# Spreading the divisors of three batches at the end of the attention

## The chip, the cores and the metric

The kernel runs on one core of one Trainium2 chip. The metric is the device time of one execution in microseconds. The core has TensorE (matrix products, results into the accumulator memory PSUM), VectorE, ScalarE and GpSimd for elementwise work, and SyncE, which here only issues DMAs. Each engine works through its own queue in order; semaphores tie the queues together.

## The reference

Eight batches of 512 tokens with 256 features go through four steps, each added to x with a gate (a tanh):

```
x = x + tanh(g_xattn[0]) * cross_attention(layernorm(x), ctx)      # 16 heads of 16
x = x + tanh(g_ffn[0])   * mixture_of_experts(layernorm(x))        # top 2 of 8
x = x + tanh(g_xattn[1]) * cross_attention(layernorm(x), ctx)      # the second one
x = x + tanh(g_ffn[1])   * fp8_linear(layernorm(x))                # one scale for the whole tensor
```

In the attention each head computes `softmax(q k^T) v`, and the heads' outputs, side by side, are multiplied by an output matrix. The softmax divides by the sum of the exponentials. This kernel first adds up the undivided products together with that sum, and divides afterwards.

## The kernel before

The kernel is a row of stages, each a block of its own: all engines have to be at the end of a block before the next one starts. The stages that matter are attention (twice, 0 and 1), then route after attention 0, and merge after attention 1.

**Attention.** There are 32 groups (8 batches with 4 groups of 4 heads). For each group TensorE makes 8 units of scores (`score_unit`, L1023) into a ring of three PSUM buffers, each of 2 x 512 columns; ScalarE takes the exponential (L1078); TensorE multiplies by the values (`values`, L1035), which have a column of ones, so that the sum of the exponentials comes as a 17th row. ScalarE copies the group's result out (`take_outputs`, L1069), SyncE stores it in DRAM (L957) and, once stored, loads it back in another layout: the rows into `BIG` (L962), the sums into `division.den` (L963). So for each batch `den` holds 16 rows, one for each head. After the last products come the copy out, the store, and the loads of the last group; SyncE's issue of these loads is its last instruction in the block. The landing is waited for in the next stage.

**Division.** The class `Division` (L846) handles the sums in two parts: EARLY is batches 0 to 5, LATE is batches 6 and 7. For each part VectorE waits until everything is loaded back and takes the reciprocal (`invert`, L868), ScalarE rounds it to a short form (`cut_high`, L872), and VectorE makes the rest (`cut_low`, L877). `spread_rows` (L894, L895) is two matmuls on TensorE that copy the reciprocal of each head over its 16 rows, into a PSUM buffer of 128 x 512; `scale` (L882) is VectorE's multiplication of the rows in `BIG` by it. Each batch needs two spreads and two scalings (k = 0, 1). EARLY's `invert` and `cut_low` stand at the end of VectorE's queue in the attention, `cut_high` at the end of ScalarE's, ahead of the last copy out. All else is in the next stage.

**Route.** Has one spread buffer `pD`. TensorE's queue: four spreads (batches 0 and 1), output product of batch 0 (L1164), a spread of batch 2, output product 1, the other spread of batch 2; then for each batch b a spread of b+3, the transposes of the normalised batch b (L1146), the output product of b+2, the second spread of b+3, and the logits (L1153). VectorE's queue: four scalings, the reciprocal of LATE, then for each batch the update of X (L1270), statistics (L337, L341), and scalings of later batches in between. GpSimd makes mean and deviation into scale and shift, ScalarE applies them (L376) and copies the transposes out (L1232). GpSimd first clears a buffer, and SyncE then stores it eight times as zeros (L1245), 1024 KB each.

**Merge.** The same without transposes and logits, with two spread buffers `pD[0]` and `pD[1]`, an update at L2119, and VectorE's greatest absolute value of each normalised batch (L2128). VectorE scales batches 0 and 1, takes the LATE reciprocal, and goes on with update b, scalings of b+2, greatest of b-1. TensorE spreads batch b+1 ahead of the output product of b.

Of the kernel before, what the change touches and what calls it, by code (L numbers as in the profile page):

```python
# [15 lines left out]
B, SEQ, D = 8, 512, 256  # L16
# [825 lines left out]
EARLY_BATCHES = 6  # L842
EARLY, LATE = range(2)


class Division:  # L846
# [23 lines left out]
    def cut_high(self, e, part):  # L870
        e.wait_ge(self.inverted, part + 1)
        e.activation(self.parts[HI][self.ROWS[part], :], self.rec[self.ROWS[part], :], ACT.Copy).then_inc(self.high, 1)  # L872

# [24 lines left out]
def attention(S, l):  # L898
# [6 lines left out]
    with ctx:  # L905
# [27 lines left out]
        def score_bank(s):  # L933
            return ring[(AHEAD + 1 + 2 * s if s < PAIRED else AHEAD + PAIRED + s) % 3]

# [9 lines left out]
        with nc.Block() as block:  # L945
# [64 lines left out]
            def _(e):  # L1010
# [49 lines left out]
                for i in range(U - 3, U):  # L1060
                    values(NG - 1, i // 2, i % 2)

            @block.scalar
            def _(e):
                def take_outputs(n):
                    e.wait_ge(summed, (n + 1) * U)
                    if n >= 2:
                        e.wait_ge(oput[n % 2], 16 * (n // 2))
                    e.activation(osb[n % 2][:, :], pout[n % 2][:, :], ACT.Copy).then_inc(taken, 1)  # L1069

                inputs.wait_stored(e)
                for n in range(NG):
                    for i in range(U):
                        t, p = i // 2, i % 2
                        e.wait_ge(scored, n * U + i + 1)
                        if p == 0 and n:
                            e.wait_ge(summed, (n - 1) * U + 2 * t + 2)
                        e.activation(pexp[t][:, 2 * p:2 * p + 2, :], score_bank(n * U + i)[:, :, :], ACT.Exp).then_inc(exped, 1)  # L1078
                        if i == 3 and n:
                            take_outputs(n - 1)  # L1080
                division.cut_high(e, EARLY)
                take_outputs(NG - 1)

            @block.vector
            def _(e):
# [49 lines left out]
                division.invert(e, EARLY)  # L1135
                division.cut_low(e, EARLY)

# [30 lines left out]
def route(S):  # L1168
    nc, division = S.nc, S.division
    ctx, sb, ps, sem = scope(S, "r")  # L1170
    with ctx:
# [11 lines left out]
        with nc.Block() as block:  # L1183
            @block.tensor
            def _(e):
                def spread(b, k):
                    if b or k:
                        e.wait_ge(division.scaled, b * KD + k)
                    division.spread_rows(e, pD, b, k)
# [19 lines left out]
                for b in range(2):  # L1209
                    for k in range(KD):  # L1210
                        spread(b, k)
                output(0)
                spread(2, 0)
                output(1)
                spread(2, 1)
                for b in range(B):
                    if b + 3 < B:
                        spread(b + 3, 0)
                    turn_normed(b)
                    if b + 2 < B:  # L1220
                        output(b + 2)
                    if b + 3 < B:
                        spread(b + 3, 1)
                    logits(b)
# [36 lines left out]
            def _(e):  # L1261
                for b in range(2):
                    for k in range(KD):
                        division.scale(e, pD, b, k)
                division.invert(e, LATE)
                for i in range(B + 2):
                    if i < B:
# [4 lines left out]
                        if i and i + 1 < B:  # L1272
                            division.scale(e, pD, i + 1, 1)
# [7 lines left out]
                        if i + 2 < B:  # L1281
                            division.scale(e, pD, i + 2, 0)
# [778 lines left out]
def merge(S):  # L2061
    nc, division = S.nc, S.division
    ctx, sb, ps, sem = scope(S, "m")
    with ctx:
# [7 lines left out]
        with nc.Block() as block:  # L2072
            @block.tensor
            def _(e):
                def spread(b):
                    for k in range(KD):
                        if b:
# [9 lines left out]
                spread(0)  # L2087
# [4 lines left out]
                for b in range(B):  # L2092
                    if b + 1 < B:
                        spread(b + 1)
                    output(b)
# [15 lines left out]
            def _(e):  # L2111
# [19 lines left out]
                scale(0)  # L2131
                scale(1)
                division.invert(e, LATE)
                for b in range(B + 1):
                    if b < B:
# [3 lines left out]
                        if b + 2 < B:  # L2139
                            scale(b + 2)  # L2140
# [208 lines left out]
```

## Time and profile before

| | us |
|---|---|
| median of three runs | 1699.51 (1696.61 to 1700.89) |
| the profiled execution | 1695.67 |
| its span in the profile | 1693.7 |
| TensorE busy in the span | 1517.4 (90%) |
| VectorE busy | 1290.3 (76%) |
| ScalarE busy | 981.7 (58%) |
| GpSimd busy | 633.5 (37%) |

The times of single instructions are from one profiled execution; zero is the start of its span. In the rows PE is TensorE's matmuls and PEld its weight loads, DVE is VectorE, ACT is ScalarE, POOL is GpSimd and SPq SyncE's queue. PEclk is the clock that TensorE was granted, as a share of 2.4 GHz. L1164 is line 1164 of the kernel. Names carry the stage as a letter: `a_` attention, `r_` route, `m_` merge, `d_` division.

### The profile page before, as it was taken

How to read it: one execution, taken by the hardware profiler on the slowest of the kernel's cores; microseconds unless marked ns; L12 is line 12 of the kernel's file. 1: busy time of each engine (PE TensorE's matmuls, PEld its weight loads, DVE VectorE, ACT ScalarE, POOL GpSimd, SP SyncE). 2: the span in 40 equal slices, each digit the busy share in tenths (PEclk: the TensorE clock that was granted, in tenths of full speed). 3: DMA queues.
4: the chain of work that ended last, by engine and by line, in shares of the span. 5: the costliest groups of instructions: out<-in, count | busy, mean ns of one | idle time of the engine just before them, and what ended most of it. 6: DMA issues, size and time to landing. Idle time of an engine off the chain costs nothing. (4 is left out here: it accounts for less than half of the span.)

```text
span 1693.7 us, 28396 instructions
## 1 busy us (share of the span) xinstructions
PE 1517.4 (90%) x10910; PEld 978.5 (58%) x10910; DVE 1290.3 (76%) x2070; ACT 981.7 (58%) x1243; POOL 633.5 (37%) x957
## 2 busy tenths in 40 slices
PE   6979999999887379999999999778879999999855
PEld 5853333333376279999999999645533333333443
DVE  5879999999565946657665564378879999999687
ACT  4737888888723134444444444335538888888544
POOL 3314555555112125344342332243324444443020
PEclk8979999999987579999999999979979999999987
DMA  7964555555263022222222221067735555544102
GB/s 237 343 203 103 121 122 122 121 122 122 69 248 103 24 60 83 89 72 79 83 83 91 72 75 35 31 211 272 228 93 119 123 122 124 122 122 101 36 1 100
DMA packets 118326, 198.58 MB, mean 117 GB/s; under 512 B 29536, under 2 KB 63136, under 8 KB 117168
## 3 DMA queue, kind: packets, MB, share of 16 engines
q1 hardware_dynamic: 83824, 111.22, 21.0%
q0 software_dynamic: 33504, 84.47, 19.4%
q8 instruction: 87, 1.43, 0.4%
q10 hardware_dynamic: 864, 1.08, 0.2%
q14 instruction: 47, 0.39, 0.1%
HBM read 117.77 MB, written 77.87 MB: 116 GB/s over the span
## 5 line engine op out<-in xcount | busy, mean ns | idle before, releaser
L1078 ACT ACTIVATE i_room<-a_ring 128x1024 f32<-128x1024 f32 x512 | 522.7, 1027 | 140.4 <-PE a_ring L1023 140.2
L450 DVE TENSOR_REDUCE logit<-a_ring 128x2 f32<-128x1024 f32 x484 | 576.6, 1220 | 26.0 <-PE a_ring L444 25.9
L1035 PE MATMUL a_pout<-i_room,values 128*17 128x256 f32 x4096 | 321.5, 387 | 0.7 <-ACT i_room L1078 0.7
L1695 ACT ACTIVATE e_full<-e_pH,b1T 128x320 f32<-128x320 f32 x256 | 135.1, 528 | 247.3 <-PE e_pH L1647 236.6
L1662 PE MATMUL e_pY<-fc_w,e_hid_hi 128*128 128x512 f32 x640 | 237.1, 407 | 0.0
L1023 PE MATMUL a_ring<-i_qk 64*128 64x512 f32 x768 | 194.4, 503 | 2.1 <-DVE logit L450 1.5
L1663 PE MATMUL e_pY<-fc_w,e_hid_lo 128*128 128x256 f32 x640 | 179.8, 281 | 0.0
L444 PE MATMUL a_ring<-i_qk 64*128 64x512 f32 x712 | 164.8, 460 | 7.4 <-DVE a_pout L1128 6.7
L1023 PEld LDWEIGHTS a_ring<-i_qk 64*128 64x128 f32 x768 | 72.7, 186 | 169.0 <-DVE logit L450 103.0
L1756 POOL DMA_INDIRECT w<-normed,slot_get x80 | 83.6, 1044 | 226.8 <-PE fc_turned L1632 200.7
L1748 DVE TENSOR_TENSOR e_hid_lo<-e_full,e_hid_hi 128x640 fp32r<-128x640 f32 x128 | 118.1, 923 | 56.1 <-ACT e_hid_hi L1704 56.1
L1647 PE MATMUL e_pH<-e_rowsT_hi,fc_w1T_hi 128*128 128x320 f32 x512 | 159.9, 312 | 0.0
L1647 PE MATMUL e_pH<-e_rowsT_lo,fc_w1T_hi 128*128 128x320 f32 x512 | 159.2, 311 | 0.0
L1647 PE MATMUL e_pH<-e_rowsT_hi,fc_w1T_lo 128*128 128x320 f32 x512 | 158.6, 310 | 0.0
L1035 PEld LDWEIGHTS a_pout<-i_room,values 128*17 128x17 f32 x4096 | 68.3, 95 | 128.9 <-issue 126.0
L1662 PEld LDWEIGHTS e_pY<-fc_w,e_hid_hi 128*128 128x128 f32 x640 | 120.3, 188 | 23.5
L1663 PEld LDWEIGHTS e_pY<-fc_w,e_hid_lo 128*128 128x128 f32 x640 | 121.3, 189 | 0.0
L1773 POOL DMA_INDIRECT ytok<-e_y,slot_put x80 | 82.7, 1034 | 93.5 <-DVE e_y L1728 78.9
L519 POOL DMA_DIRECT2D i_qk<-key_centre x42 | 24.0, 573 | 211.4 <-PE a_ring L1023 211.4
L1704 ACT ACTIVATE e_hid_hi<-e_full 128x640 fp32r<-128x640 f32 x128 | 94.7, 740 | 11.9 <-ACT e_full L1695 0.4
L1647 PEld LDWEIGHTS e_pH<-e_rowsT_hi,fc_w1T_hi 128*128 128x128 f32 x512 | 97.0, 189 | 5.6
L444 PEld LDWEIGHTS a_ring<-i_qk 64*128 64x128 f32 x712 | 67.8, 187 | 54.8 <-ACT i_room L1078 30.9
(326 smaller groups left out, 2532.0 us busy)
## 6 DMA issues: line engine op xcount, KB each, us to landing
ks<-i_room SPq DMA_DIRECT2D x64, 256.0 KB, 4.5
outs<-a_osb SPq DMA_DIRECT2D x64, 256.0 KB, 2.7
qs<-i_room SPq DMA_DIRECT2D x60, 256.0 KB, 4.2
fc_raw<-in_L_ffn_fc_w SPq DMA_DIRECT2D x15, 1024.0 KB, 5.5
i_qk<-ks POOLq DMA_DIRECT2D x84, 128.0 KB, 3.4
i_qk<-qs POOLq DMA_DIRECT2D x84, 128.0 KB, 3.6
BIG<-outs SPq DMA_DIRECT2D x64, 128.0 KB
ytok<-r_zeros SPq DMA_DIRECT2D x8, 1024.0 KB
```

The lines of the kernel that those rows point to most:

```text
L444: mm = e.matmul(bank[:, hh, :], q[at, p, t * P:(t + 1) * P], k[at, p, :], start=True, stop=True)
L450: return e.tensor_reduce(nmax[:, :].rearrange("p (x y t) -> p x y t", x=2, y=2)[:, :, p, t], bank[:, :, :], AX.X, ALU.max, negate=True)
L1023: mm = e.matmul(score_bank(n * U + i)[:, hh, :], k[j][at, p, t * P:(t + 1) * P], q[j][at, p, :], start=True, stop=True)
L1035: mm = e.matmul(pout[n % 2][32 * h:32 * h + VW, at], v[:, b * TPB + t, g * HG + h, :], pexp[t][:, h, at], start=(t == 0 and half == 0), st ...
L1078: e.activation(pexp[t][:, 2 * p:2 * p + 2, :], score_bank(n * U + i)[:, :, :], ACT.Exp).then_inc(exped, 1)
L1647: mm = e.matmul(pH[h][:, 0:WIDE], w1T[x][pl][:, k, f * P:(f + 1) * P], rowsT[j][pr][:, k, h * WIDE:(h + 1) * WIDE], start=(k == 0 and n_pa ...
L1662: e.matmul(pY[t][:, :, :], hid[s % 3][HI][:, token], w2[x][:, f, :, :], start=(f == 0), stop=False)
L1663: mm = e.matmul(pY[t][:, HI, :], hid[s % 3][LO][:, token], w2[x][:, f, HI, :], start=False, stop=(f == KF - 1))
L1695: e.activation(full[s % 2][:, h * WIDE:(h + 1) * WIDE], pH[h][:, 0:WIDE], ACT.Silu, bias=S.b1T[:, n * KF + f:n * KF + f + 1]).then_inc(act, 1)
L1704: e.activation(hid[s % 3][HI][:, :], full[s % 2][:, :], ACT.Copy).then_inc(hi, 1)
L1748: e.tensor_tensor(hid[s % 3][LO][:, :], full[s % 2][:, :], hid[s % 3][HI][:, :], ALU.subtract).then_inc(lo, 1)
L1756: e.indirect_dma_start(rows[:, t, :], None, S.normed[:, :], bass.IndirectOffsetOnAxis(ap=S.slot_get[:, c:c + 1], axis=0)).then_inc(ldr[0 i ...
```

## The change

The spreads and scalings of the first three batches (`SCALED_AHEAD`) move from route and merge to the end of the attention. The spreads go to the three score buffers, batch b to the one of the third, second and last score unit from the end (`spread_bank`): batch 0 before the products of the last key tile, batches 1 and 2 behind them. `cut_high` of EARLY goes from ScalarE to VectorE (`copy_high`). Route and merge begin with the output product on TensorE and with the reciprocal of LATE on VectorE; their later spreads and scalings are of one batch further on.

```diff
@@ class Division
+    def copy_high(self, e, part):
+        e.wait_ge(self.inverted, part + 1)
+        e.tensor_copy(self.parts[HI][self.ROWS[part], :], self.rec[self.ROWS[part], :]).then_inc(self.high, 1)
@@ attention
+        def spread_bank(b, kd):
+            return score_bank(NG * U - 3 + b)[:, kd, :]
...
-                for i in range(U - 3, U):
-                    values(NG - 1, i // 2, i % 2)
+                values(NG - 1, TPB - 2, 1)
+                for kd in range(KD):
+                    division.spread_rows(e, spread_bank(0, kd), 0, kd)
+                for half in range(2):
+                    values(NG - 1, TPB - 1, half)
+                for b in range(1, SCALED_AHEAD):
+                    for kd in range(KD):
+                        division.spread_rows(e, spread_bank(b, kd), b, kd)
...
-                division.cut_high(e, EARLY)
                 take_outputs(NG - 1)
...
                 division.invert(e, EARLY)
+                division.copy_high(e, EARLY)
                 division.cut_low(e, EARLY)
+                for b in range(SCALED_AHEAD):
+                    for kd in range(KD):
+                        division.scale(e, spread_bank(b, kd), b, kd)
@@ route
-                for b in range(2):
-                    for k in range(KD):
-                        spread(b, k)
                 output(0)
-                spread(2, 0)
+                spread(SCALED_AHEAD, 0)
                 output(1)
-                spread(2, 1)
+                spread(SCALED_AHEAD, 1)
                 for b in range(B):
-                    if b + 3 < B:
-                        spread(b + 3, 0)
+                    if b + SCALED_AHEAD + 1 < B:
+                        spread(b + SCALED_AHEAD + 1, 0)
                     turn_normed(b)
                     if b + 2 < B:
                         output(b + 2)
-                    if b + 3 < B:
-                        spread(b + 3, 1)
+                    if b + SCALED_AHEAD + 1 < B:
+                        spread(b + SCALED_AHEAD + 1, 1)
                     logits(b)
...
-                for b in range(2):
-                    for k in range(KD):
-                        division.scale(e, pD, b, k)
                 division.invert(e, LATE)
...
-                        if i and i + 1 < B:
-                            division.scale(e, pD, i + 1, 1)
+                        if i and i + SCALED_AHEAD - 1 < B:
+                            division.scale(e, pD, i + SCALED_AHEAD - 1, 1)
...
-                        if i + 2 < B:
-                            division.scale(e, pD, i + 2, 0)
+                        if i + SCALED_AHEAD < B:
+                            division.scale(e, pD, i + SCALED_AHEAD, 0)
@@ merge
-                        if b:
+                        if b > SCALED_AHEAD:
                             e.wait_ge(division.scaled, (b - 1) * KD + k + 1)
...
-                spread(0)
+                output(0)
...
                 for b in range(B):
-                    if b + 1 < B:
-                        spread(b + 1)
-                    output(b)
+                    if b:
+                        output(b)
+                    if b + SCALED_AHEAD < B:
+                        spread(b + SCALED_AHEAD)
...
-                scale(0)
-                scale(1)
                 division.invert(e, LATE)
...
-                        if b + 2 < B:
-                            scale(b + 2)
+                        if b + SCALED_AHEAD < B:
+                            scale(b + SCALED_AHEAD)
```

## Rows read from the trace of the kernel before

**Rows 1.** Windows of the routing stage: stretch, length, each engine busy, PEclk, DMA share, GB/s.

```profile
460.00:465.00 5.00, 0.76 (x16) 0.17 (x8) 0.69 (x1) 0.73 (x2) 0.02 (x1) 0.96 0.23 76
465.00:470.00 5.00, 3.27 (x6) 1.50 (x6) 1.37 (x2) 0.00 (x0) 1.79 (x1) 0.50 0.63 240
470.00:480.00 10.00, 9.22 (x34) 7.47 (x34) 7.52 (x10) 0.62 (x1) 0.00 (x0) 0.76 1.01 419
480.00:490.00 10.00, 7.50 (x29) 5.64 (x28) 5.69 (x17) 5.06 (x9) 3.90 (x8) 0.83 0.92 369
...
500.00:510.00 10.00, 10.00 (x64) 9.11 (x64) 6.78 (x23) 4.12 (x6) 2.58 (x6) 1.00 0.31 104
```

**Rows 2.** Timeline, first seam, TensorE: start, duration, what, idle before and its releaser.

```profile
459.70 1.06 PE L1035 MATMUL a_pout<-i_room,values 128*17 128x256 f32 x16 [0.34 <-ACT i_room L1078]
465.17 0.76 PE L894 MATMUL r_pD<-d_parts,d_pick 96*128 96x512 f32 x1 [4.41 <-PEq L945]
```

**Rows 3.** Timeline, first seam, SyncE's queue.

```profile
461.45 0.34 SPq L957 DMA_DIRECT2D outs<-a_osb  x1
...
463.45 0.51 SPq L962 DMA_DIRECT2D BIG<-outs  x1
```

**Rows 4.** Timeline, start of route, VectorE.

```profile
466.40 0.69 DVE L882 TENSOR_TENSOR BIG<-BIG,r_pD 128x512 f32<-128x512 f32 x1 [5.54 <-PE r_pD L895]
...
473.12 3.35 DVE L868 RECIPROCAL d_rec<-d_den 32x512 f32<-32x512 f32 x1
477.13 1.28 DVE L1270 SCALAR_TENSOR_TENSOR X<-r_pY,tg,X 128x1024 f32<-128x1024 f32 x1 [0.66 <-PE r_pY L1164]
```

**Rows 5.** DMA busy tenths, 462 to 468, in 40 slices of 0.15 us.

```profile
DMA  0189994090000122222221314011822221100999
```

**Rows 6.** The same, 1587 to 1595, in 40 slices of 0.2 us.

```profile
DMA  0000001899321321222222300401223230000000
```

**Rows 7.** Timelines, start of merge: SyncE's last row load, TensorE's first instruction, VectorE.

```profile
1589.58 0.51 SPq L962 DMA_DIRECT2D BIG<-outs  x1
...
1591.29 0.77 PE L894 MATMUL m_pD<-d_parts,d_pick 96*128 96x512 f32 x1 [4.42 <-PEq L945]
...
1596.36 3.35 DVE L868 RECIPROCAL d_rec<-d_den 32x512 f32<-32x512 f32 x1
1600.25 1.28 DVE L2119 SCALAR_TENSOR_TENSOR X<-m_pY,tg,X 128x1024 f32<-128x1024 f32 x1 [0.53 <-PE m_pY L1164]
```

**Rows 8.** Timeline, merge, TensorE: two spreads start, then the product behind them.

```profile
1609.31 0.58 PE L894 MATMUL m_pD<-d_parts,d_pick 96*128 96x512 f32 x1
...
1610.43 3.62 PE L1164 MATMUL m_pY<-wo,BIG 128*128 128x256 f32 x16
```

**Rows 9.** Timeline, route: transposes of batches 3 to 6, and batch 5's activations.

```profile
507.85 1.04 PE L1146 MATMUL r_pH<-ident,BIG 128*128 128x128 f32 x8
...
514.89 1.03 PE L1146 MATMUL r_pH<-ident,BIG 128*128 128x128 f32 x8
...
518.05 2.08 ACT L376 ACTIVATE BIG<-X,r_shift,r_rstd 128x256 f32<-128x256 f32 x4 [1.07 <-POOL r_shift L370]
...
521.39 1.07 PE L1146 MATMUL r_pH<-ident,BIG 128*128 128x128 f32 x8
...
527.46 1.07 PE L1146 MATMUL r_pH<-ident,BIG 128*128 128x128 f32 x8
```

**Rows 10.** Timeline, merge, VectorE: updates of batches 5, 6 and 7.

```profile
1626.72 1.27 DVE L2119 SCALAR_TENSOR_TENSOR X<-m_pY,tg,X 128x1024 f32<-128x1024 f32 x1
...
1632.06 1.28 DVE L2119 SCALAR_TENSOR_TENSOR X<-m_pY,tg,X 128x1024 f32<-128x1024 f32 x1
...
1636.21 1.27 DVE L2119 SCALAR_TENSOR_TENSOR X<-m_pY,tg,X 128x1024 f32<-128x1024 f32 x1
```

**Rows 11.** Timeline, route, TensorE: output products of batches 2 and 3.

```profile
486.69 4.50 PE L1164 MATMUL r_pY<-w,BIG 128*128 128x256 f32 x16
...
494.63 3.62 PE L1164 MATMUL r_pY<-w,BIG 128*128 128x256 f32 x16
```

More of the change, by code:

```diff
@@ L842 @@
 EARLY_BATCHES = 6
+SCALED_AHEAD = 3
 EARLY, LATE = range(2)
@@ L1186, in spread @@
                 def spread(b, k):
-                    if b or k:
-                        e.wait_ge(division.scaled, b * KD + k)
+                    e.wait_ge(division.scaled, b * KD + k)
                     division.spread_rows(e, pD, b, k)
```

## The prediction

> **What bounds the kernel now.** I first read the busy times of the engines in stretches around the end of the first attention [rows 1]. In the middle of the routing stage TensorE is busy for all of 10.00 us of 10.00 and sets the pace. At the seam between the attention and the routing nobody works: 460 to 465 has 0.76 us of TensorE and 0.69 us of VectorE. From 465 to 470 TensorE has 3.27 us of work at the lower of its two clocks (0.50, 1.2 GHz), and VectorE 1.37 us. So the seam is a chain of waits.
>
> The timelines of the engines show its links. The last exponential releases the last sixteen product instructions at 459.70 us, which end at 460.76 [rows 2]. ScalarE copies the sums out, and SyncE stores them at 461.45, starts to load them back at 463.45 [rows 3], and has by that done the last thing that the block waits for. TensorE's first instruction of routing starts at 465.17, after 4.41 us without work [rows 2]. Then four spreads (two matmuls each, into the one buffer `pD`) and four scalings alternate until 473.1; the reciprocal of the late batches takes 3.35 us beside the output product of batch 0; and VectorE's first update of X, which needs that product, starts at 477.13 [rows 4]. From the stage's start to that update: 477.13 - 465.17 = 11.96 us.
>
> The merge has the same seam: start 1591.29, first update 1600.25, 8.96 us. It is shorter because it has two spread buffers [rows 7]. Its loop is bound by VectorE: updates follow each other at 5.34 us where scalings lie between them and at 4.15 us where none do [rows 10].
>
> **The change, part by part.** The sum is made for both seams and both ends of the stages.
>
> *Reciprocals of six batches cut on VectorE instead of ScalarE.* Their reciprocal stands in VectorE's queue right behind the last maxima, and all that VectorE still does in 460 to 465 is 0.69 us, the subtraction that waited for ScalarE's copy [rows 1]. So the copy of 96x512 (at most near the 0.69 us of a scaling of 128x512 [rows 4]) and the subtraction lie in idle time, earlier than now. ScalarE loses a copy that stood beside the last products, whose end set the time of the copy out. Cost and gain: 0.
>
> *Spread of batch 0 ahead of the last products.* Its four matmuls stand in TensorE's queue before the products of the last key tile. Two spreads at the higher clock take 1610.43 - 1609.31 = 1.12 us from start to start [rows 8]. The idle 0.34 us in which TensorE waited for the last exponential [rows 2] hides a part; 0.78 us is left, which moves the last products, the copy out, the store, the load back and the stage's start. The bounds are 0.5 (four matmuls at the 0.21 us pitch of a dense row, less the 0.34) and 1.1 (nothing hidden). I take 0.75 us, twice.
>
> *Spreads of batches 1 and 2 and six scalings at the block's end.* They start after the last products, near 461.5. Four spreads take 2 x 1.12 = 2.24 us and end near 463.7; the scalings follow at about 0.65 us each, the last ending near 464.8. SyncE's load of the sums follows that of the rows [rows 3] by about half a microsecond and is issued by 464.5 + 0.75 = 465.2. So they are hidden by the round trip of the sums, with 0.4 us to spare. Without that cover each late microsecond costs one (the third rival). They go to six half-buffers, so they don't alternate as in the routing stage.
>
> *The stage begins with the output product.* In the stage's start there is now a race of two. (a) Output product of batch 0: a product takes 3.62 us at the higher clock and took 4.50 us where part of it lay at the lower one [rows 11]; wholly at the lower one it would be twice 3.62, 7.2 us. (b) The reciprocal of the late batches, now VectorE's first instruction. It waits for the last load back; behind it in VectorE's queue is the first update, and TensorE waits for that with the spread after the next. Before, this wait was covered by four scalings. Nothing shows the landing itself, so I read the DMA traffic. In routing the light traffic of the loads ends with the 35th slice of 0.15 us, at 467.3, and two slices later the zero stores begin [rows 5]; in the merge it ends with the 33rd slice of 0.2 us, at 1593.6 [rows 6]. That is 2.1 and 2.3 us after the stage's start. With 3.35 us for the reciprocal and 0.1 us for the hand-over: 5.6 and 5.8 us. (b) ends later than (a), unless (a) is cold all through. The landing is bounded below by the 2.0 us that a store took (461.45 to 463.45 [rows 3]), which would give about 1 us more gain in each; and above by the merge's reciprocal, which began at 1596.36 without waiting, 6.8 us after the load's issue at 1589.58 [rows 7].
>
> Routing: 11.96 - 5.6 - 0.75 = **5.6 us** gained. Merge: 8.96 - 5.8 - 0.75 = **2.4 us**.
>
> The wait is a place where a rule can be weighed. The row shows traffic until 467.3 from a load issued at 463.45. The Trainium skill (DMA: Bandwidth & Descriptors, Rules for kernel authors) says to issue a DMA early, compute, and wait for its semaphore late; this change makes the wait early, against that rule. Its section Anatomy of one DMA adds that the semaphore comes only after the last byte's receipt, most of some 2 us of fixed cost; if all of that lay behind the last slice of traffic, both seams would gain 2 us less, an estimate from that page which makes the total about 6. By the rows, the store's whole round trip was 2.0 us with its traffic in the middle of it, so I don't take that.
>
> *One batch fewer to spread at the end.* Everything after the first update keeps its order; only the spreads are of one batch later, so that they run out one batch sooner. In routing TensorE is the bound. Its transposes of batches 3 to 6 start at 507.85, 514.89, 521.39 and 527.46: 7.04 us with two spreads between them, 6.50 with one, 6.07 with none [rows 9]. One batch less saves 7.04 - 6.07 = **0.97 us**. The normalised rows must still be there in time: batch 5's are done at 518.05 + 2.08 = 520.1, 1.3 us before its transposes, so that it holds. In the merge VectorE saves the two scalings of one batch, 5.34 - 4.15 = 1.19 us [rows 10]; less 0.1 us, an allowance for ScalarE's activations, which the greatest values wait for: **1.1 us**.
>
> *TensorE's clock.* Before, its mean over 460 to 465 was 0.96, although TensorE had been idle since 460.76, and then 0.50 [rows 1, 2]. Now it is idle from about 463.7 to 465.9, so I expect the product at the higher clock; since (b) decides, this is worth nothing. After the second product TensorE waits for the first normalised batch. Before, it did so too, within 480 to 490, where its clock has a mean of 0.83, and the next product took 4.50 in place of 3.62 us [rows 1, 11]. The gap now grows by the 2 us by which (b) ends behind (a). I take the same loss, thus 0; the bounds are 0.9 + 0.9 us gained (product and transposes both warm) and as much lost.
>
> **Sum.** 5.6 + 2.4 + 0.97 + 1.1 = **10.1 us**. The profiled execution took 1695.67 us (span 1693.7), so it would be 1685.6. The median of the three runs shown is 1699.51, 3.8 us above the profiled one; against it the forecast is **1689.4 us**, 0.59% less.
>
> **Rivals.**
> 1. *The loads land late and the reciprocal is bare.* At the upper bound, 6.8 us after the issue, the first updates come at 463.45 + 6.8 + 0.75 + 3.35 = 474.35 and at 1600.5: gains of 2.8 and -0.2. With the ends of the stages 4.7 us: 1694.8. For it: the landing is not in a row, and something else may land after the traffic seen. Against it: the traffic stops.
> 2. *The clock holds in the gap and the loads land early.* 10.1 + 1.8 + up to 2: 1686 to 1688. For it: a product at the start warms the array just before the gap. Against it: the gap is longer.
> 3. *The work at the block's end doesn't fit under the round trip,* so the seam is only moved. If spread and scaling alternated at the 2.0 us of the routing stage (four from 466.40 to 473.1 [rows 4]), the four of batches 1 and 2 would end at 469.4 and the stage start 4.2 us later than in the forecast; the loads have then landed, and the product (3.6 us) decides. Gains 3.4 and 0.5, with the ends 6.0: 1693.5. Against it: the buffers are separate.
> 4. *Slower: the late loads are caught by the zero stores.* In routing GpSimd clears a buffer and SyncE writes it out eight times, 1024 KB each, beginning two slices after the loads' last [rows 5], at 419 GB/s [rows 1]: 20 us. Before, the late batches' reciprocal came 5 us later, and their use later still. If the last load's packets were to finish only with these stores (467.5 + 20 + 0.75 = 488.3), the first update would be at 491.7, 14.6 us later than before; less 0.97 and 3.5 for the merge, 10 us slower: 1709.6. It decides from a landing at 478.3 on (477.13 - 3.35 + 4.5), 15 us after the issue. The Trainium skill (DMA: Bandwidth & Descriptors, Two DMAs through the same engine are not ordered) says that packets of one queue start in order but needn't complete in it, which leaves room for this. Against it: start and stores move together, and before, the loads' traffic was over when they began.
>
> **How the numbers follow.** Forecast 0.66, rival 1 0.13, rival 2 0.07, rival 3 0.08, rival 4 0.06. About 0.3%, 5 us, is what a measurement of this kernel can tell from no change. The forecast counts as faster but for 0.01; rival 2 wholly; rival 1 lies at that bound (0.05 faster, 0.08 within), rival 3 just past it (0.05 and 0.03); rival 4 is slower. Faster 0.82, same 0.12, slower 0.06. The forecast's own bounds (0.35 us either way for each shift, 1 for each landing, 1.8 for the clock) give 1687 to 1692. The range takes in rivals 1 to 3 and the 2 us by which the runs before lie about their median: 1685.5 to 1695.5.
>
> **What would show it.** Right: routing's first update of X about 5.7 us after the stage's first TensorE instruction, its reciprocal waiting for a DMA first and ending just before that update; the stage's start 0.75 us later than before, at about 465.9; no spread between the fourth and seventh batch's transposes; merge's updates at 4.15 us from batch 5 on. Wrong: a reciprocal that starts over 3.5 us after the stage's start (rivals 1, 4); a scaling that ends after SyncE's last issue (rival 3); a routing loop that no longer takes 7.04 us; an output product of 4.5 us or more in place of 3.62 after the second one.

## The result and the profile after

| | before | changed | ratio, 95% interval |
|---|---|---|---|
| first comparison, 8 runs each | 1698.61 | 1691.24 | 0.9961 (0.9948 to 0.9973) |
| second comparison, 5 runs of the changed kernel | 1698.69 | 1690.64 | 0.9946 (0.9933 to 0.9958) |

The change makes the kernel 7.4 us faster by the first pair of medians and 8.1 us by the second; by the ratios it is 6.6 and 9.2 us. The forecast was 10.1 us, 1689.4. The time lies in the range, and the size was too large by 2.0 to 2.7 us. The timed runs alone only half show that shortfall: the first interval stands for 4.6 to 8.8 us, the second for 7.1 to 11.4, and 10.1 lies outside the first and inside the second. The lines below show it better.

The profiled execution has a span of 1690.5 us, only 3.2 less than before. Most of that difference to 7.4 is not in the parts that changed. The table cuts both executions at the same instructions; the last exponential of an attention is the natural zero of its seam. The last column has, for the stretches that no kernel of this case edits, the least and the greatest over all profiles.

| stretch, us | before | changed | difference | over all profiles |
|---|---|---|---|---|
| start to the last exponential of attention 0 | 459.65 | 461.92 | +2.27 | 458.7 to 461.9 |
| last exponential to route's first update | 17.48 | 12.79 | -4.69 | |
| route's first update to its end | 63.72 | 62.09 | -1.63 | |
| placing to the last exponential of attention 1 | 1044.91 | 1045.87 | +0.96 | 1044.3 to 1047.9 |
| last exponential to merge's first update | 14.49 | 12.72 | -1.77 | |
| merge's first update to its end | 44.80 | 44.43 | -0.37 | |
| quantising stage | 48.65 | 50.68 | +2.03 | 47.5 to 50.8 |

The four changed stretches give 8.5 us. The three others gave back 5.3 us in this execution, and they wander by 3 us each from one profile to the next. So a single pair of spans says little here, and I judge the terms by their own stretches and the total by the timed runs.

Now the lines that answer to the rows of before. TensorE at the first seam: start, duration, what, idle before and its releaser. The first answers to the last products of [rows 2], the second is the new first instruction of routing.

```profile
462.69 1.06 PE L1043 MATMUL a_pout<-i_room,values 128*17 128x256 f32 x16
...
468.02 5.25 PE L1181 MATMUL r_pY<-w,BIG 128*128 128x256 f32 x16 [2.24 <-PEq L953]
```

The last products start 0.77 us after the last exponential (461.92), and before it was 0.05. The idle time at the seam is 2.24 us in place of 4.41. The stage starts 6.10 us after the last exponential in place of 5.52, that is 0.58 us later.

VectorE in the same place, to be held against [rows 4]:

```profile
462.33 1.28 DVE L887 TENSOR_TENSOR BIG<-BIG,a_ring 128x512 f32<-128x512 f32 x2 [10.06 <-PE a_ring L900]
464.45 2.48 DVE L887 TENSOR_TENSOR BIG<-BIG,a_ring 128x512 f32<-128x512 f32 x4 [0.83 <-PE a_ring L900]
471.33 3.35 DVE L869 RECIPROCAL d_rec<-d_den 32x512 f32<-32x512 f32 x1 [4.40 <-DMA d_den<-outs]
474.71 1.28 DVE L1280 SCALAR_TENSOR_TENSOR X<-r_pY,tg,X 128x1024 f32<-128x1024 f32 x1
```

The six scalings are done at 466.93. Then comes the wait, with its releaser named for the first time: 4.40 us for the DMA of the sums. The first update starts right behind the reciprocal, 6.69 us after the stage's start; before it was 11.96. SyncE's queue, as [rows 3]:

```profile
464.44 0.34 SPq L965 DMA_DIRECT2D outs<-a_osb  x1
...
466.45 0.51 SPq L970 DMA_DIRECT2D BIG<-outs  x1
467.00 0.48 SPq L971 DMA_DIRECT2D d_den<-outs  x1
```

The landing is 471.33 - 466.45 = 4.88 us after the rows' load was issued. Merge on VectorE, as [rows 7, 10]; the updates of batches 0 to 2 and 5 to 7:

```profile
1592.01 3.35 DVE L869 RECIPROCAL d_rec<-d_den 32x512 f32<-32x512 f32 x1 [4.33 <-DMA d_den<-outs]
1595.39 1.28 DVE L2130 SCALAR_TENSOR_TENSOR X<-m_pY,tg,X 128x1024 f32<-128x1024 f32 x1
...
1600.49 1.28 DVE L2130 SCALAR_TENSOR_TENSOR X<-m_pY,tg,X 128x1024 f32<-128x1024 f32 x1
...
1606.52 1.28 DVE L2130 SCALAR_TENSOR_TENSOR X<-m_pY,tg,X 128x1024 f32<-128x1024 f32 x1 [0.60 <-PE m_pY L1181]
...
1622.56 1.27 DVE L2130 SCALAR_TENSOR_TENSOR X<-m_pY,tg,X 128x1024 f32<-128x1024 f32 x1
...
1626.71 1.27 DVE L2130 SCALAR_TENSOR_TENSOR X<-m_pY,tg,X 128x1024 f32<-128x1024 f32 x1
...
1630.99 1.27 DVE L2130 SCALAR_TENSOR_TENSOR X<-m_pY,tg,X 128x1024 f32<-128x1024 f32 x1
```

From batch 5 on the updates are 4.15 and 4.28 us apart, one batch sooner than before. But the third update is 6.03 us behind the second, and it waits for TensorE. Before, the same two were 5.34 us apart:

```profile
1605.34 1.28 DVE L2119 SCALAR_TENSOR_TENSOR X<-m_pY,tg,X 128x1024 f32<-128x1024 f32 x1
...
1610.68 1.28 DVE L2119 SCALAR_TENSOR_TENSOR X<-m_pY,tg,X 128x1024 f32<-128x1024 f32 x1
```

TensorE in the changed kernel:

```profile
1593.50 3.62 PE L1181 MATMUL m_pY<-wo,BIG 128*128 128x256 f32 x16
1600.03 0.50 PE L899 MATMUL m_pD<-d_parts,d_pick 96*128 96x512 f32 x1 [2.91 <-DVE BIG L887]
...
1601.35 5.12 PE L1181 MATMUL m_pY<-wo,BIG 128*128 128x256 f32 x16
```

After the product of batch 1 TensorE is idle for 2.91 us, and the next product takes 5.12 in place of 3.62 us. The windows (columns as in [rows 1]) have the clock: full through the gap, then 0.75 and 0.60 once work is back.

```profile
1597.00:1600.00 3.00, 0.12 (x1) 0.00 (x0) 2.90 (x11) 0.00 (x0) 1.28 (x2) 1.00 0.00 0
1600.00:1602.00 2.00, 1.97 (x6) 1.45 (x7) 1.97 (x3) 0.84 (x2) 0.96 (x3) 0.75 0.00 0
1602.00:1605.00 3.00, 3.00 (x9) 2.41 (x9) 2.97 (x11) 1.24 (x3) 1.22 (x2) 0.60 0.00 0
```

Route's transposes of batches 3 to 6, as [rows 9]:

```profile
504.85 1.03 PE L1163 MATMUL r_pH<-ident,BIG 128*128 128x128 f32 x8
511.35 1.07 PE L1163 MATMUL r_pH<-ident,BIG 128*128 128x128 f32 x8
517.41 1.07 PE L1163 MATMUL r_pH<-ident,BIG 128*128 128x128 f32 x8
523.48 1.07 PE L1163 MATMUL r_pH<-ident,BIG 128*128 128x128 f32 x8
```

They are 6.50, 6.06 and 6.07 us apart, where they were 7.04, 6.50 and 6.07. One spread still stands between the first two of them (the prediction's sign had none between the fourth and the seventh batch's), and the saving over the three is the 0.98 us of one batch.

### The profile page after: what moved, and what is told of

Read it like the earlier page. It is cut to its first block and busy times, and to the rows that moved or that the text cites. A ratio compares the mean times of both kernels' runs of the same rounds, so it can differ in the third digit from the quotient of the medians.

```text
span 1690.5 us, 28396 instructions
## 1 busy us (share of the span) xinstructions
PE 1514.6 (90%) x10910; PEld 977.8 (58%) x10910; DVE 1292.6 (76%) x2072; ACT 979.7 (58%) x1241; POOL 631.9 (37%) x957
```

## The experiments

Each was timed in four to six runs, in three sets, with the kernel before in every set (its medians are 1698.69, 1698.73 and 1699.43 us). So across sets the ratios are compared, and within the first set, which has the changed kernel too, the medians as well. The changed kernel stands at 0.9961 and 0.9946. The interval of a ratio is 0.0012 to 0.0017 to either side, 2 to 3 us, so that differences of 2 or 3 us between two versions rest on the profiles more than on the timed runs.

**The changed kernel again, and where the shortfall is.** No edit.

> The changed kernel once more, beside the others. Theory A: each stage's first update is held by the late batches' reciprocal, which starts when the last load back has landed, 4.8 to 4.9 us after its issue (I had read 3.9 to 4.0 from the traffic). Then the reciprocal again starts 3.2 to 3.4 us after the stage's start in route and merge, and the times of all other parts may wander. Theory B: the shortfall (about 7 us in place of 10.1) is not in the seams but in the stages behind them, such as the quantising stage, which took 50.7 us in place of 48.6 in the profiled execution. Then that stage is 50 us or more again. By A it may come out anywhere between 48 and 51. Ratio to the kernel before 0.995 to 0.997.

Measured: 0.9946 (0.9933 to 0.9958). The late reciprocal starts 3.58 us after the stage's start in route (just past the 3.5 us that the prediction had as a sign of rivals 1 and 4; against the issue of the load it is 5.15 us, not rival 1's 6.8) and 3.17 in merge, and the quantising stage takes 48.75 us. So theory B falls: the two microseconds in that stage come and go. The landing is there each time. What is also new in this profile is how much the clock can cost in route:

```profile
481.02 1.97 PE L1163 MATMUL r_pH<-ident,BIG 128*128 128x128 f32 x8 [0.49 <-ACT BIG L376]
482.78 5.59 PE L1181 MATMUL r_pY<-w,BIG 128*128 128x256 f32 x16
```

The third output product takes 5.59 us; it was 3.87 in the first profile and 4.50 before [rows 11]. This makes the stretch from the first update to the end of route 63.82 in place of 62.09 us.

**Batch 0's spreads behind the last products.**

```diff
-                for kd in range(KD):
-                    division.spread_rows(e, spread_bank(0, kd), 0, kd)
                 for half in range(2):
                     values(NG - 1, TPB - 1, half)
-                for b in range(1, SCALED_AHEAD):
+                for b in range(SCALED_AHEAD):
```

> All six spreads stand behind the last products; batch 0's no longer stands ahead of them. By my sum the hoisted spread costs 0.72 us in each seam (the last products started 0.77 us after the last exponential in place of 0.05). Without it the sums are copied out 0.7 us earlier, but the six scalings now end about 0.6 us behind SyncE's last issue, so that the stage starts only some 0.1 us earlier in either; the landing comes 0.7 us earlier and with it the first update: 1.4 us faster in all. If the loads' landing is not what holds the update, but the stage's start or the output product, the gain is under 0.4 us.

Measured: 0.9936 (0.9924 to 0.9949), 1688.5 us, faster than the changed kernel beside it by 2.1 us in the medians and 1.7 in the ratios, with intervals that overlap. Its last products start 0.05 us after the last exponential again. Its VectorE at the first seam:

```profile
460.79 3.68 DVE L887 TENSOR_TENSOR BIG<-BIG,a_ring 128x512 f32<-128x512 f32 x6 [11.46 <-PE a_ring L900]
467.86 3.35 DVE L869 RECIPROCAL d_rec<-d_den 32x512 f32<-32x512 f32 x1 [3.40 <-DMA d_den<-outs]
```

The scalings end at 464.47, while SyncE's last issue ended at 463.84; the stage starts 5.81 us after the last exponential, so this end of the block is set by VectorE. Behind SyncE's last issue alone it would have started some 0.4 us earlier (464.4, by the 0.54 us that lay between the two in the changed kernel). The first updates come 12.26 and 12.16 us after the exponential; in the two profiles of the changed kernel it was 12.79 and 13.06, and 12.72 and 12.66. So the hoisted spread does cost 0.5 us or more in each seam. Rival 3's mechanism (work that doesn't fit under the round trip) is real for the stage's start, with 0.4 us, but here the first update doesn't feel it, since it waits for the landing (3.40 us in the line above).

**Two batches ahead in place of three.** `SCALED_AHEAD = 2`.

> Only two batches are spread and scaled in the attention instead of three; route and merge still begin with the output product and the reciprocal. By the terms of my sum the starts of the stages keep their gain (first update 6.6 us after the stage's start in both) and the gain at the ends is gone: 0.97 us in route and 1.1 us in merge, so 2.1 us slower than the changed kernel. A rival: the gain at the ends is hidden by the norm's chain, then within 0.5 us of the changed kernel.

Measured: 0.9959 (0.9946 to 0.9973), 1693.05 us against 1690.64 for the changed kernel beside it; the intervals overlap, so the timed difference of 2.4 us only fits the expected 2.1. The profile decides. Route's updates are 7.04 and 6.53 us apart at the end, where the changed kernel has 6.53 and 6.07, and merge's 5.34 and 4.15 in place of 4.15 and 4.28: about the 1.0 us in each that the third batch buys. In merge most of it isn't seen in the stretch (44.80 us in place of 44.43), since this kernel has no slow third update (5.35 us). Its first output product there took 6.70 us, with a granted clock of 0.50 for its first 6 us, and ended only 0.04 us before the first update; so TensorE had no gap behind the second product.

**Route's late reciprocal where VectorE has time.**

```diff
-                division.invert(e, LATE)
                 for i in range(B + 2):
...
-                        if i == 0:
+                        if i == 2:
                             division.cut_low(e, LATE)
                         if i + SCALED_AHEAD < B:
                             division.scale(e, pD, i + SCALED_AHEAD, 0)
+                        if i == 1:
+                            division.invert(e, LATE)
```

(On ScalarE `cut_high` goes behind the second set of activations.)

> In route alone the late batches' reciprocal moves from VectorE's first place to behind the statistics of batch 1, its copy behind ScalarE's second set of activations and its remainder behind the statistics of batch 2; merge is untouched. Theory A: route's first update no longer waits for the landing but for the output product, which ends 3.6 us (higher clock) to 5.3 us (partly lower clock) after the stage's start; so the update comes 1.4 to 3 us earlier than the 6.7 us of the changed kernel, and the kernel is 1.4 to 3 us faster. If the product or the clock, not the landing, holds the first update, nothing changes.

Measured: 0.9933 (0.9920 to 0.9946), 1687.87 us, faster than the changed kernel beside it by 2.8 us in the medians and 2.2 in the ratios; the intervals overlap. Route on VectorE:

```profile
470.08 1.28 DVE L1280 SCALAR_TENSOR_TENSOR X<-r_pY,tg,X 128x1024 f32<-128x1024 f32 x1 [4.83 <-PE r_pY L1181]
...
478.22 3.35 DVE L869 RECIPROCAL d_rec<-d_den 32x512 f32<-32x512 f32 x1
482.04 1.28 DVE L1280 SCALAR_TENSOR_TENSOR X<-r_pY,tg,X 128x1024 f32<-128x1024 f32 x1 [0.47 <-PE r_pY L1181]
```

The first update comes 3.73 us after the stage's start, and now it waits for TensorE. The reciprocal lies between the scalings and the third update, which still waits for TensorE by 0.47 us. So it costs nothing there. Behind the first update more was gained than I expected: 60.53 in place of 62.09 or 63.82 us. The remainder is no longer in the way of the first scaling, TensorE's gap is short, and its transposes take 1.09 in place of 1.97 us and the third product 3.62.

**Both edits together.**

> The two edits that each helped, together: all spreads behind the last products, and route's late reciprocal moved behind the statistics of batch 1. They act on different waits (the round trip of the sums; the landing in route), but in route the landing no longer matters, so of the first only the earlier stage start (0.3 us) is left there, and 0.5 us in merge. Expected 2.2 + 0.8 = 3 us faster than the changed kernel, about 1687. If their gains simply added it would be 3.9.

Measured: 0.9914 (0.9897 to 0.9930), 1683.13 us. That is more than expected. In its profile route runs from the last exponential to its end in 70.1 us (changed kernel 74.9 and 76.9) and merge in 55.7 (57.2 and 57.1); together some 7 us less. In this profile merge's third update came after 5.35 us. The gap on TensorE was short this time, 0.73 us in place of 2.91, since the opening product had taken 5.38 us:

```profile
1579.64 5.38 PE L1179 MATMUL m_pY<-wo,BIG 128*128 128x256 f32 x16 [1.75 <-PEq L953]
...
1590.41 0.50 PE L899 MATMUL m_pD<-d_parts,d_pick 96*128 96x512 f32 x1 [0.73 <-DVE BIG L887]
...
1591.58 3.62 PE L1179 MATMUL m_pY<-wo,BIG 128*128 128x256 f32 x16
```

The interval of the ratio is 5.6 us wide, and I can't say more closely how the two edits add.

**The disputed term by itself: the sums are loaded first.**

```diff
-                    e.dma_start(out_rows(...), S.outs[l][n, :, 0:DH, :]).then_inc(back, 16)
-                    e.dma_start(division.den[...], S.outs[l][n, :, DH, :]).then_inc(back, 16)
+                    e.dma_start(division.den[...], S.outs[l][n, :, DH, :]).then_inc(division.back[part], 16)
+                    e.dma_start(out_rows(...), S.outs[l][n, :, 0:DH, :]).then_inc(
+                        division.back[part] if part == EARLY else division.rows_back, 16)
```

(The late reciprocal waits for the sums alone; the first scaling of batch 6 waits for `rows_back`.)

> The changed kernel with one edit: SyncE loads the sums back before the rows, and for the last two batches the reciprocal waits for the sums alone. This measures the disputed term by itself. Theory A: the late reciprocal starts about 0.8 us after the stage's start in place of 3.3, in both stages (it did so in merge in the kernel with both other edits). Merge's first update then comes at 4.1 in place of 6.6 us, and TensorE's gap behind it is shorter; route's comes when the slower of reciprocal (4.2) and output product (3.7, or 5.4 if partly at the lower clock) is done. Expected 1.3 to 2.5 us in route and 2.5 to 3.2 in merge, 4 to 5.5 us faster than the changed kernel. Rival: the landing is not the cause, then under 1 us.

Measured: 0.9915 (0.9901 to 0.9928), 1685.53 us; against the changed kernel's two ratios 5 and 8 us faster. Route:

```profile
463.37 0.25 SPq L973 DMA_DIRECT2D d_den<-outs  x1
...
466.30 3.35 DVE L870 RECIPROCAL d_rec<-d_den 32x512 f32<-32x512 f32 x1 [2.50 <-DMA d_den<-outs]
471.72 1.28 DVE L1284 SCALAR_TENSOR_TENSOR X<-r_pY,tg,X 128x1024 f32<-128x1024 f32 x1 [2.07 <-PE r_pY L1185]
```

The sums are there 2.93 us after their issue, 1.31 us after the stage's start in place of 3.31. In merge it is 1.15 us, and the first update comes 10.67 us after the last exponential in place of 12.7. So the landing was what held the update. In route the update came no earlier in this execution (12.93 us): the output product took 6.69 us, with a granted clock of 0.50 for its first 6 us, and became the bound. The gain came behind it, 60.71 us to the end of route, since TensorE worked on through what had been its gap. Both scenes of the race in my prediction are seen, one in each stage.

**All three edits.** The kernel with both edits, with the sums loaded first, twice.

> As the kernel called both, but SyncE loads the sums back before the rows, and for the last two batches the reciprocal waits for the sums alone (the rows of batch 6 are waited for before their scaling). Theory A (the landing holds merge's first update): the sums' load is issued 0.55 us earlier and needn't wait for the 128 KB of rows, so merge's reciprocal starts 1 us or more earlier after the stage's start (2.0 in place of 3.0 us) and the first update with it, 5.3 in place of 6.3 us: 1 us faster than both. If the wait is a fixed time after the issue of whatever load is last, only 0.55 us; if it isn't the landing at all, nothing.

> The kernel with all three edits that helped (spreads behind the last products, route's late reciprocal later, sums loaded first) once more, beside the two others: ratio to the kernel before 0.990 to 0.992, about 1682 us.

Measured: 0.9908 (0.9894 to 0.9922) and 0.9906 (0.9891 to 0.9921), 1681.67 and 1682.96 us. Merge on VectorE in the first:

```profile
1583.59 3.35 DVE L870 RECIPROCAL d_rec<-d_den 32x512 f32<-32x512 f32 x1 [1.05 <-DMA d_den<-outs]
1586.97 1.28 DVE L2134 SCALAR_TENSOR_TENSOR X<-m_pY,tg,X 128x1024 f32<-128x1024 f32 x1
```

The reciprocal starts 0.73 us after the stage's start (the stage's start had waited for VectorE's scalings, so that more of the landing lies ahead of it), and merge's first update comes 9.92 us after the last exponential, where the kernel with both edits had 11.95. By the ratios this is about 16 us under the kernel before and 7 to 9 under the changed one. It has the lowest ratios of all, but those of the kernel with both edits and of the one with only the sums loaded first lie within its intervals.

**TensorE's gap in merge filled with work.**

```diff
+                    if b == 1:
+                        for _ in range(12):
+                            e.matmul(pZ[:, :], pick, division.parts[HI][rows, :], start=True, stop=True)
```

> The changed kernel with twelve more matmuls of 512 columns in merge, behind the output product of batch 1, where TensorE is idle for 2.9 us (their result is not used). Theory: that gap lets the clock fall to 1.2 GHz, so that the next output product takes 5.1 to 5.3 us in place of 3.6, and merge's third update comes 6.03 us after the second in place of 5.34. With the gap filled the product takes 3.6 us and merge is 0.7 us shorter. If the product is slow for another reason (the accumulators, the new order of spreads), it stays above 4.8 us. No difference in the total that can be measured with certainty.

Nothing uses the result of the twelve matmuls. Measured: 0.9952 (0.9939 to 0.9966), 1689.25 us, which can't be told from the changed kernel's time; the reading rests on the profile. TensorE in merge, and the windows of the same stretch:

```profile
1592.24 3.62 PE L1181 MATMUL m_pY<-wo,BIG 128*128 128x256 f32 x16
1595.51 3.10 PE L2110 MATMUL m_pZ<-d_parts,d_pick 96*128 96x512 f32 x12
...
1600.25 3.62 PE L1181 MATMUL m_pY<-wo,BIG 128*128 128x256 f32 x16
```

```profile
1599.00:1601.00 2.00, 1.92 (x8) 1.44 (x9) 1.97 (x4) 0.78 (x2) 1.02 (x3) 1.00 0.03 8
1601.00:1604.00 3.00, 3.00 (x16) 2.62 (x15) 2.96 (x11) 1.30 (x3) 1.16 (x2) 1.00 0.00 0
```

The product takes 3.62 us at the full clock, the third update comes after 5.35 us, and merge is 43.73 us from the first update on, where it was 44.43: the 0.7 us expected. One profile could be luck, but the others fall into line. The third product of merge is slow (4.86 to 5.30 us) in four profiles: both of the changed kernel, and those of the two kernels before this one that change only the place of the spreads or only route's reciprocal. In all four TensorE was idle for 2.6 to 3.2 us behind the second product, and merge took 44.43 to 44.47 us from the first update on. In the five others that have the same order of work behind merge's first update (both edits, the sums first, all three edits twice, the high parts on ScalarE) that idle time was at most 1.4 us, because the opening product was slow or the first update early; the third product took 3.62 us, and merge 43.74 or 43.75. So the slow product goes with the long gap, and it costs 0.7 us.

**Merge's late reciprocal moved as well.** As in route, on top of both edits.

> As the kernel called both, with merge's late reciprocal also moved, behind the scalings that follow the statistics of batch 1. In route this paid because VectorE has idle time there. In merge VectorE has none: the first update comes 2.7 us earlier (3.7 us after the stage's start), but the reciprocal then stands in a busy queue and costs 3.35 us. The gap on TensorE goes away, and with it 0.7 us. Expected within 0.5 us of both. If the head wait was pure loss (rival), 2.7 us faster than both.

Measured: 0.9933 (0.9917 to 0.9948), 1686.05 us, slower than the kernel with both edits (0.9914) by 3 us, with an uncertainty of as much, so that the profile has to say it. Merge on VectorE:

```profile
1590.16 1.28 DVE L2131 SCALAR_TENSOR_TENSOR X<-m_pY,tg,X 128x1024 f32<-128x1024 f32 x1 [0.35 <-PE m_pY L1179]
...
1594.49 3.35 DVE L869 RECIPROCAL d_rec<-d_den 32x512 f32<-32x512 f32 x1
...
1599.01 1.28 DVE L2131 SCALAR_TENSOR_TENSOR X<-m_pY,tg,X 128x1024 f32<-128x1024 f32 x1
1605.22 1.27 DVE L2131 SCALAR_TENSOR_TENSOR X<-m_pY,tg,X 128x1024 f32<-128x1024 f32 x1
```

The first update comes 2.4 us earlier, but the interval with the reciprocal in it grows by 3.5 us, to 8.85. TensorE then runs out of work for longer, and its next product takes 4.93 us, which makes the next interval 6.21. From the last exponential to merge's end it is 57.2 us in place of 55.7, in one profile of each. Here, where the engine is the bound, the work costs its full time wherever it stands, and the head of the stage, where the engine waits anyhow, is the cheapest place.

**The high parts on ScalarE again.**

```diff
                 division.invert(e, EARLY)
-                division.copy_high(e, EARLY)
                 division.cut_low(e, EARLY)
...
+                division.cut_high(e, EARLY)
                 take_outputs(NG - 1)
```

> The changed kernel with one part undone: the high parts of the first six batches' reciprocals are cut by ScalarE behind its last exponential again. My sum gave this part no cost and no gain. But now the spread of batch 0 stands ahead of the last products and needs the parts: copy 0.65, remainder 0.69, then the spreads 1.12 us after the last exponential, so that the last products start 2.5 us after it in place of 0.77. Expected 1.7 us later in each seam, 3.4 us slower than the changed kernel. If my sum's view (idle time either way) held, no difference.

Measured: 0.9966 (0.9954 to 0.9978), 1693.97 us. Its VectorE at the first seam:

```profile
461.14 0.69 DVE L882 TENSOR_TENSOR d_parts<-d_rec,d_parts 96x512 fp32r<-96x512 f32 x1 [11.35 <-ACT d_parts L873]
```

The parts are ready 1.2 us after the last exponential, the spreads and then the last products behind them, and the first updates come 15.28 and 14.62 us after the exponential, in place of some 12.9 and 12.7: 2.4 and 1.9 us later. The timed loss against the two ratios of the changed kernel is 0.8 and 3.4 us, less than the 4.3 us of the profile's two seams.

## Why the prediction was right, and where it was off

**What bounds the kernel, and the sign.** Right: both seams were chains of waits, and the work moved into them was hidden. The first updates come 4.69 and 1.77 us earlier against the last exponential.

**The spread ahead of the last products,** forecast 0.75 us later for each stage's start. The last products are 0.72 us later, nearly as forecast, the stages' starts 0.58 us (6.10 in place of 5.52). Right in mechanism; the term was 0.2 us too large. (Its lower bound used 0.21 us from one matmul of a spread to the next; in the trace of the changed kernel it is 0.23.)

**The landing** is the term that was mis-sized. I put it 2.1 and 2.3 us after the stage's start, with the reciprocal's start at once. It was 3.31 and 3.24 us. The stage's start was itself nearer to the load's issue by 0.15 us; the rest, 1.0 us in route and 0.8 in merge, is the load. Against its issue I had read 3.9 and 4.0 us, from the end of the light traffic in [rows 5, 6]; it was 4.88 and 4.81. The change did not move it. "Nothing shows the landing itself" was wrong: no view prints it, but the kept trace of the kernel before holds the times at which the DMAs counted up the semaphore of the late loads. The last came at 468.32 us in route and at 1594.56 in merge, 4.87 and 4.98 us after the issues and about 1.0 us behind the end of the traffic. The DMA row of the changed kernel's merge, 1586 to 1594 in slices of 0.2 us, shows the same lag:

```profile
DMA  8996214041122220220012222210000000000000
```

The last busy slice ends at 1591.4, 4.2 us after the issue at 1587.20, and the wait ends at 1592.01, 0.6 us later. The Trainium skill (DMA: Bandwidth & Descriptors, Anatomy of one DMA) says, of DMAs that GpSimd issues, that the semaphore comes only after the receipt of the last byte, and puts that receipt at most of some 2 us of fixed cost. These loads are SyncE's. The order of things agrees with the trace; the lag behind the last traffic is 0.6 us here and 1.0 us in the execution before, not most of 2. I had set it to nothing, and the trace lies between.

**The rule spoken against.** The Trainium skill (DMA: Bandwidth & Descriptors, Rules for kernel authors) says to wait late. The runs bear it out in route, where VectorE has idle time later: the early wait cost the changed kernel 3 us at the first update, and moving it gave 2.2 to 2.8 us in the timed runs. In merge the later place made the stage 1.5 us longer in the profile. The wait itself was gone there too, and the first update 2.4 us earlier; the loss is the reciprocal behind the wait, 3.35 us in the queue of the engine that sets the pace, and 0.9 us of the slow product behind TensorE's longer gap.

**Rival 1** (late landing) was right in kind and too large in size: its bound of 6.8 us from the issue was not reached, with 4.9 in the first profile and at most 5.2 in any. **Rival 2** did not come. **Rival 3** did not happen in the changed kernel (scalings end at 466.93, the last issue at 467.48, 0.55 us of cover where I gave 0.4), and, as soon as the cover was shortened, did with 0.4 us at the stage's start, which the wait for the landing hid. **Rival 4** did not happen: the landing is as late in merge, which has no zero stores, as in route.

**The ends of the stages,** forecast 0.97 and 1.1 us: 7.04 - 6.07 = 0.97 us in route and 5.34 - 4.28 = 1.06 us in merge. Right.

**TensorE's clock.** In route I took the loss in the gap as unchanged, with 1.8 us either way. It differs between executions of the same kernel: the third product took 4.50 before and 3.87 or 5.59 after. I had also expected the opening product at the higher clock. In merge it was (3.69 us), in route not (5.25 and 5.38 us, with a granted clock of 0.50 in its first 3 us); the reciprocal still ended later, so that here it cost nothing. In merge I gave the clock no term at all, since VectorE bounds it, and that step failed: the gap of 2.91 us behind the second product costs 0.7 us, shown by filling it and by the profiles in which it was short. The Trainium skill (TensorE: Matmul & The Clock Gate, HAM oscillation) warns of idle gaps between bursts that throw the array back to its lower clock; the trace agrees in kind, with 5.12 in place of 3.62 us behind the gap. I had weighed the clock only where TensorE is the bound.

**The high parts on VectorE.** "Cost and gain 0" was the wrong way to price it. The copy itself is free, but without it the first updates would have come 2.4 and 1.9 us later in the profile (0.8 to 3.4 us for the two together in the timed runs); the step should have been priced together with the spread that needs it.

**The sum.** 10.1 less 1.1 and 0.8 for the first updates (6.69 and 6.62 us after the start in place of 5.6 and 5.8), plus 0.35 for the stages' starts, less 0.7 for the gap in merge, gives 7.8; the timed differences are 7.4 and 8.1. The four changed stretches of the profile give 8.5, since route's third product took 0.6 us less there than before, which is the clock's term and changes from one execution to the next. That 7.8 comes so near to the timed differences is in part luck, as the stages no edit touches wander by more than that.

## What to carry to other kernels

When a wait is moved from under cover to the head of a queue, price it by when a semaphore came in some place where an engine really waited for that DMA, and where there is none, put the end of its traffic down as a lower bound only. Ask for each wait which of the things waited for is needed: here 8 KB of sums stood behind 128 KB of rows that nobody needed before batch 6. A step that takes TensorE's work away ahead of a wait lengthens its idle gap, and the price may be a slow clock in the piece behind it, even where another engine sets the pace.

## What was not expected of the hardware

- Loads of the same store: 8 KB of sums, issued first, were usable 2.7 us (merge) and 2.9 us (route) after their issue; rows of 128 KB with the sums behind them 4.7 to 5.2 us after the issue of the rows, over all profiles in which an engine waited for them.
- In route an output product that opened the stage took 3.69, 5.25, 5.38 or 6.69 us in different profiles, after 1.4 to 3.2 us in which TensorE had nothing to do. The same happened in merge, with 3.69 us in most and 5.38 or 6.70 in three. I don't know what decides it.
- Stages that no edit touched took between 47.5 and 50.8 us (quantising) in the profiles. From 24 to 29 us behind the stage's start TensorE's granted clock was 0.97 in the one with 48.65 us and 0.50 in the one with 50.68. The clock is the likely cause; this was not tested.
